# Four-layer graph network on one core: wide bf16 matmuls added to the fourth and fifth pass, a VectorE update cut in thirds

### What does this kernel compute?

```python
x = layernorm(x + gru(x, scatter_add(relu([x[src], x[dst], w] @ W1.T + b1) @ W2.T + b2, dst)))   # layer 0
x = layernorm(x + x @ w0.T + b0 + neighbour_sums(x @ w1.T + b1))                                 # layer 1, both directions
x = layernorm(x + relu([x, mean_at_dst(relu([x[src], x[dst]] @ Wm + bm))] @ Wu + bu))            # layer 2
x = layernorm(x + gelu(((1 + eps) * x + sum_at_dst(gelu([x[src], attr] @ Wm + bm))) @ Wu + bu))  # layer 3
# the GRU of layer 0:
#   r = sigmoid(i_r + h_r); z = sigmoid(i_z + h_z); n = tanh(i_n + r * h_n); (1 - z) * n + z * x
```

### What was edited?

Two things. TensorE gets extra matmuls of a bf16 bias row by ones, 512 columns wide, into a PSUM bank that the next bias matmul starts afresh: 20 as pass 3 and 20 as pass 4 begins (after a wait for the last scatter of the pass before), and one ahead of each update chunk of both passes, three per block in pass 3 and one in pass 4. In pass 1, VectorE's three instructions of the gate update become nine of 256 columns, set between other work in another order.

```diff
+WARM = 20
...
-        diff_done = event("diff_done", {1: 1})
-        zd_done = event("zd_done", {1: 1})
+        diff_done = event("diff_done", {1: 3})
+        zd_done = event("zd_done", {1: 3})
...
-        y_done = event("y_done", {1: 1, 2: 1, 3: 3, 4: 1})
+        y_done = event("y_done", {1: 3, 2: 1, 3: 3, 4: 1})
...
+            def keep_warm(c, n):
+
+                for _ in range(n):
+                    pe.matmul(pG[:, c, :], ones65[:, :], bias_of("gru"), start=True, stop=True)
+
             def update_chunk(ph, b, k):
...
                     per = D if ph == 3 else 2 * D
+                    if ph > 2:
+                        keep_warm(g0, 1)
                     pe.matmul(pG[:, g0, 0:n * D], ones65[:, :], bias_of(name, n * D), start=True, stop=False)
...
                 def body(s, ph=ph, f=NORM_SKEW[ph]):
+                    if first(s) and ph == 3:
+                        pe.wait_ge(dst_added, 32 * PAIRS * 3)
+                        keep_warm(0, WARM)
...
             def body4(s):
                 if first(s):
+                    pe.wait_ge(dst_added, 32 * PAIRS * 4)
+                    keep_warm(0, WARM)
                     transpose_chunk(4, s, 0)
...
+            def minus_x(b, k):
+
+                if k == 0:
+                    dve.wait_ge(tanh_done.sem, tanh_done.at(1, b))
+                    dve.wait_ge(in_rows.sem(b), in_rows.at(1, b))
+                dve.tensor_tensor(groups(diff[b.p], k * CH, CH), groups(act_n[b.p], k * CH, CH), x_of(1, b, k * CH, CH),
+                                  ALU.subtract).then_inc(diff_done.sem, 1)
+
+            def times_z(b, k):
+
+                dve.wait_ge(diff_done.sem, diff_done.at(1, b, k))
+                v = groups(diff[b.p], k * CH, CH)
+                dve.tensor_tensor(v, groups(gates[b.p], k * CH, CH, 2 * D)[:, :, D:2 * D], v, ALU.mult
+                                  ).then_inc(zd_done.sem, 1)
+
+            def plus_2x(b, k):
+
+                dve.wait_ge(zd_done.sem, zd_done.at(1, b, k))
+                if k == 0:
+                    y_free(1, b)
+                dve.scalar_tensor_tensor(groups(y[b.q], k * CH, CH), x_of(1, b, k * CH, CH), 2.0,
+                                         groups(diff[b.p], k * CH, CH), ALU.mult, ALU.add).then_inc(y_done.sem, 1)
+
             def body1(s):
...
                 if s.real:
                     plus_n(s, 0)
+                if h.real:
+                    minus_x(h, 0)
                 newton_steps(1, m, 2, 3)
                 if s.real:
                     plus_n(s, 1)
+                if h.real:
+                    minus_x(h, 1)
                 newton_steps(1, m, 3, 4)
+                if f.real:
+                    square_sums(1, f)
                 if h.real:
-                    dve.wait_ge(tanh_done.sem, tanh_done.at(1, h))
-                    dve.wait_ge(in_rows.sem(h), in_rows.at(1, h))
-                    dve.tensor_tensor(groups(diff[h.p], 0, G), groups(act_n[h.p], 0, G), x_of(1, h, 0, G), ALU.subtract
-                                      ).then_inc(diff_done.sem, 1)
+                    minus_x(h, 2)
                 newton_steps(1, m, 4, 5)
                 if h.real:
-
-                    dve.wait_ge(diff_done.sem, diff_done.at(1, h))
-                    dve.tensor_tensor(groups(diff[h.p], 0, G), groups(gates[h.p], 0, G, 2 * D)[:, :, D:2 * D],
-                                      groups(diff[h.p], 0, G), ALU.mult).then_inc(zd_done.sem, 1)
+                    times_z(h, 0)
                 newton_steps(1, m, 5, 6)
                 if h.real:
-
-                    dve.wait_ge(zd_done.sem, zd_done.at(1, h))
-                    y_free(1, h)
-                    dve.scalar_tensor_tensor(groups(y[h.q], 0, G), x_of(1, h, 0, G), 2.0, groups(diff[h.p], 0, G), ALU.mult, ALU.add
-                                             ).then_inc(y_done.sem, 1)
+                    times_z(h, 1)
                 newton_steps(1, m, 6, 7)
                 if s.real:
                     times_r(s, 2)
+                if h.real:
+                    times_z(h, 2)
                 newton_steps(1, m, 7, 8)
                 if s.real:
                     plus_n(s, 2)
+                if h.real:
+                    plus_2x(h, 0)
                 newton_steps(1, m, 8, 9)
-                if f.real:
-                    square_sums(1, f)
-                newton_steps(1, m, 9, 10)
                 if h.real:
+                    plus_2x(h, 1)
+                newton_steps(1, m, 9, 12)
+                scale(1, m)
+                if h.real:
+                    plus_2x(h, 2)
                     row_sums(1, h)
-                newton_steps(1, m, 10, 11)
                 if (s - 5).real:
                     build_same(1, s - 5)
-                newton_steps(1, m, 11, 12)
                 if h.real:
                     center(1, h)
-                scale(1, m)
```

More of the change, by code:

```diff
@@ L849, in gate_chunk @@
                 if (b - 2).real:
-                    act.wait_ge(zd_done.sem, zd_done.at(1, b - 2))
+                    act.wait_ge(zd_done.sem, zd_done.at(1, b - 2, 2))
                 c = bank(1, b, k)
@@ L858, in tanh @@
                 if (b - 2).real:
-                    act.wait_ge(diff_done.sem, diff_done.at(1, b - 2))
+                    act.wait_ge(diff_done.sem, diff_done.at(1, b - 2, 2))
                 act.activation(act_n[b.p][:, :], pre_n[b.p][:, :], ACT.Tanh).then_inc(tanh_done.sem, 1)
```

### What did one profiled run look like?

The page is one execution under the profiler, slowest core; times in us unless marked ns, Lnnn a source line. Parts: engine busy times, 40 slices in busy tenths (PEclk is TensorE's granted clock), DMA queues, the critical chain, the costliest instruction groups (busy, mean ns, idle before and its releaser), DMA issues. The chain is left out here.

```text
span 4326.9 us, 74708 instructions
## 1 busy us (share of the span) xinstructions
PE 3090.7 (71%) x16758; PEld 2516.5 (58%) x16758; DVE 2909.4 (67%) x7208; ACT 1626.3 (38%) x4024; POOL 2986.1 (69%) x2361
## 2 busy tenths in 40 slices
PE   2666666568888888878866666666659998885554
PEld 1444444356666666666655555555558997774443
DVE  3444444347777777767757666666658679996998
ACT  0111111134444444444433232222224334444998
POOL 6777777757878888878877777777757558872000
PEclk9999999999999999999977777776767559996887
DMA  9455554456666666666658787777757568874665
GB/s 343 126 129 133 132 135 118 116 96 140 132 134 137 141 140 134 135 130 136 136 109 270 215 226 212 221 220 222 210 121 170 123 138 185 186 171 127 215 217 179
DMA packets 887069, 709.69 MB, mean 164 GB/s; under 512 B 607177, under 2 KB 683182, under 8 KB 886978
## 3 DMA queue, kind: packets, MB, share of 16 engines
q1 hardware_dynamic: 694870, 592.56, 45.6%
q0 software_dynamic: 185024, 90.27, 17.9%
q10 hardware_dynamic: 7084, 25.91, 1.5%
HBM read 406.14 MB, written 302.27 MB: 164 GB/s over the span
## 5 line engine op out<-in xcount | busy, mean ns | idle before, releaser
L595 POOL DMA_INDIRECT sums<-summed,s_rows x784 | 1273.2, 1624 | 456.1 <-issue 274.7
L562 POOL DMA_INDIRECT rows<-sums,g_rows x980 | 993.9, 1014 | 313.5 <-issue 280.4
L675 PE MATMUL pT<-ident,rows 128*128 128x128 f32 x3136 | 604.9, 312 | 239.8 <-DMA rows<-sums,g_rows 143.0
L844 ACT COPY xt<-pT 128x512 f32<-128x512 f32 (+1 forms) x980 | 487.0, 497 | 428.9 <-PE pT L675 419.3
L693 PE MATMUL pG<-w_gru,xt 128*128 128x256 f32 x2352 | 642.9, 397 | 0.0
L675 PEld LDWEIGHTS pT<-ident,rows 128*128 128x128 f32 x3136 | 443.5, 174 | 283.0 <-DMA rows<-sums,g_rows 169.1
L693 PEld LDWEIGHTS pG<-w_gru,xt 128*128 128x128 f32 x2352 | 473.2, 201 | 100.2 <-issue 9.3
L1048 DVE TENSOR_TENSOR same<-keyr,pD 128x512 f32<-128x512 int32 (+1 forms) x392 | 214.5, 547 | 455.9 <-PE pG L764 445.2
L698 PE MATMUL pG<-bias,ones 65*128 65x256 bf16 (+2 forms) x686 | 235.5, 343 | 373.7 <-ACT xt L844 367.4
L562 POOL DMA_INDIRECT rows<-x,g_rows x392 | 380.7, 971 | 120.8 <-issue 101.8
L700 PE MATMUL pG<-w_u,xt 128*128 128x64 f32 (+1 forms) x2744 | 436.8, 309 | 0.0
(11 more groups left out here) (129 smaller groups left out, 6230.5 us busy)
## 6 DMA issues: line engine op xcount, KB each, us to landing
x_nodes<-xn SPq DMA_DIRECT2D x294, 256.0 KB
rows<-x_nodes SPq DMA_DIRECT2D x294, 256.0 KB
keyr<-key_rows SPq DMA_DIRECT2D x196, 256.0 KB
sums<-zeros SPq DMA_DIRECT2D x98, 512.0 KB, 4.2
rows<-sums SPq DMA_DIRECT2D x196, 256.0 KB
rows<-sums SPq DMA_DIRECT2D x98, 512.0 KB
sums<-zeros SPq DMA_DIRECT2D x98, 260.0 KB, 3.8
rows<-sums SPq DMA_DIRECT2D x98, 260.0 KB
```

The source lines that it names most:

```text
L562: pool.indirect_dma_start(to[:, 0, :], None, src, bass.IndirectOffsetOnAxis(g_rows[:, b.c, col:col + 1], 0)).then_inc(done.sem(b), 16)
L595: pool.indirect_dma_start(dst, bass.IndirectOffsetOnAxis(s_rows[:, b.c, col:col + 1], 0), summed[b.q][:, at:at + n], None, compute_op=ALU. ...
L675: t = pe.transpose(pT[:, c, i * P:(i + 1) * P], rows[b.q][:, at:at + P], ident[:, :])
L844: act.copy(xt[c][:, 0:n], pT[:, c, 0:n]).then_inc(t_copied.sem, 1)
```

### What were the times without the change?

| | before |
|---|---|
| median of 3 runs | 4481.4 us (4304.64, 4481.4, 4544.09) |
| the profiled execution's own time | 4328.66 us |
| its span | 4326.9 us |
| its mean granted TensorE clock | 0.866 |
| busy: PE, DVE, ACT, POOL | 3090.7, 2909.4, 1626.3, 2986.1 us (71, 67, 38, 69%) |

### What did the forecast say?

The prediction took GpSimd's indirect DMAs to bound pass 1, TensorE's clock pass 3, and VectorE and ScalarE to be over 92% busy in pass 4. Its sum was 4329 - 36 - 20 = 4273 us; expected 4275, between 4225 and 4380.

### Faster or slower?

New time over old: 1.0856, so slower.

The changed kernel took 4672.0 us (median of 4 runs, 4643.5 to 4692.7), the kernel before 4393.0 us beside it (4298.8 to 4544.1): 1.0856 of it, 95% interval 1.0756 to 1.0957. The ratio is between undisturbed runs; for the kernel before that leaves out those in which TensorE's clock was low for longer, so it is larger than the ratio of the medians, 1.064. The profiled execution after took 4676.8 us, at a mean granted clock of 0.782 where it was 0.866 before.

The account below looks back on a forecast made before the run.

Parts of the forecast that it names:

- If the extra work holds the clock, the 70 us come back.: Pass 3: about 27.5 blocks at the low level cost 2.55 us each, 70 us, regained if extra matmuls hold the clock.
- The rival: Pass 3: clock falls anyway, wide matmuls take 0.60 us each, a block 10.9 us; pass grows 356 us to 4685; slower 0.08.
- The spread of the times before as the share of pass 3 at the low level.: Pass 3: the median before, 153 us above the profiled run, was read as 60 more blocks at the low level.
- the 36 predicted: Pass 3: net gain of 36 us, the 70 us regained less 34 us for the extra matmuls.
- A block at full clock may take 6.87 us, 34 us in all.: Pass 3: three wide matmuls at 405 ns add 1.2 us to TensorE's 5.65 of 6.52 us; 34 us over 98 blocks.
- at most 20 us: Pass 4: VectorE and ScalarE busy over 92% at clock 0.85; holding it gives at most 6% of 390 us, say 20.
- 0 us: Pass 1: GpSimd's indirect DMAs set the pace and VectorE has time to spare, so six more, shorter instructions per block change nothing.
- The 20 at each start.: Starts of passes 3 and 4: the 20 matmuls lie beside the first loads and cost 2 or 3 us.

### Why was the prediction wrong?

The main cause: the extra matmul put ahead of every update (the filler, for short) runs over 65 of 128 rows, the first number in the profile's `65*128`. Over 65 rows it did not hold TensorE's clock in pass 3, and at the low level of the clock it costs its time in full, 1.31 us for the three of a block. With a bf16 filler over 128 rows of data the kernel took 4263.5 us, with it over 65 rows of the same data 4661.8 us; nothing else in the program differed, and the kernel before took 4383.1 and 4460.8 us beside them. The changed kernel, with 65 rows of ones and a bias row, took 4672.0 us.

**"If the extra work holds the clock, the 70 us come back."** This is the step that failed. The 70 us are what the prediction put on the part of pass 3 that the profiled execution before spent at the low level, and it took the clock for a matter of whether TensorE has work. The trace before already spoke against that, and the row was in front of me: from 3400 to 3500 us TensorE was busy 100.00 of 100 us, at 0.50. It was not for want of work that the clock stayed low there. The kernel after then ran its whole pass 3, 1080 us, at 0.50, busy 100 of 100 us in each stretch from 3200 to 4100 us, and at the start of the pass 20 wide matmuls back to back took 8.71 us without any change of the clock. The Trainium skill, "TensorE: Matmul & The Clock Gate", Part 1, says that the default state is throttled and that "activity releases the throttle". In these stretches being busy did not release it. The two runs that differ in rows alone show what the difference was here: 0.50 with 65 rows in nearly all of pass 3, 1.00 with 128. Why the rows count stays open. So does why the clock falls: each of the six falls inside pass 3, over five traces, came within 2 us of a wait of TensorE of 0.73 to 1.20 us, but four waits of 0.72 to 1.14 us in these and the fp32 trace brought none.

**The price if it failed came out nearly right.** The rival worked out in the prediction, three matmuls of 0.60 us at the low level on top of the low block, 10.9 us per block and 4685 us in all, is nearly what happened: 10.67 us per block and 4672 us. It came out right partly by luck, by errors that cancel. A block at the low level without the filler is 9.36 us, measured over a pass that was low from end to end, not 9.07 (the last 11 us of the stretch that gave 9.07 were already at the full level), and a filler adds 0.44 us, not 0.60: in the trace matmuls overlap, and the durations in the rows are longer than the distance from start to start. Outside pass 3 the rival had nothing, and there 40 us of gain in pass 1 stand against 60 us of loss in pass 4. The right rival had a chance of 0.08.

**The split of pass 3's 334 us.** With the thirds alone, and pass 3 low throughout, the pass took 953.7 us: the low level by itself is worth 208 us over the profiled run before, in which it was low for about 240 us. The remaining 126 us, 1079.6 less 953.7, are the fillers' own time (98 blocks at 1.31 us are 128). With the 42 us that they add to pass 4 this is most of the 183 us by which the changed kernel, at 4672.0, lies above the thirds alone at 4488.9. That the pass can fall to the low level needs nothing of the change: it fell in the kernel before. Whether the 65 row filler, or the thirds, make it stay low longer is not shown; the times are in favour of it. None of the 12 executions with 65 row fillers ahead of every update, over three kernels, was under 4600 us; of the 8 executions with the thirds but without those fillers one took 4255.1 us, and the kernel before reached 4277.1 us on another chip.

**The spread of the times before as the share of pass 3 at the low level.** This held as far as it was tested. With the clock held by the filler over 128 rows, 11 executions lay within 1.2% (4225.7 to 4277.9 us), where the kernel before ranged from 4277.1 to 4493.0 beside them, at mean granted clocks of 0.883 and 0.812 for these two; that the difference lies in pass 3 was read from a trace for one execution only. The 4263.5 us are within 12 us of the 4275 that were predicted for a clock that is held, and that is luck in part. In the profiled execution, the fastest of the 11, pass 3 gave 73 us, twice the 36 predicted, with fillers that cost nothing there; pass 1 gave 32 that were put at 0, and pass 4 lost 4 where 20 were hoped for. The 70 us for the clock itself were sized about rightly, and the means to hold it was not right.

**"A block at full clock may take 6.87 us, 34 us in all."** The prediction put three fillers at 0.405 us each on top of TensorE's busy time in a block. That is too large for bf16. With the filler over 128 rows a block took 6.41 us. A filler's duration is 383 ns, but the next matmul starts 0.22 us after its start, so three cost TensorE 0.66 us and fit beside VectorE, which is at 96.68 of 100 us. An fp32 filler of 256 columns took a block to 6.93 us.

**Pass 4, "at most 20 us" of gain.** It lost 60 us. The prediction read from VectorE's and ScalarE's 92% that the clock is worth little here and put the filler's own time at nothing. Here is the kernel before at the low level (start, us), and under it the kernel after at the same level:

```profile
4125.26 0.61 PE L698 MATMUL pG<-bias,ones 65*128 65x512 bf16 x1 [1.33 <-ACT xt L844]
4125.66 1.91 PE L700 MATMUL pG<-w_u,xt 128*128 128x128 f32 x8
4127.36 1.06 PE L675 MATMUL pT<-ident,rows 128*128 128x128 f32 x4
4129.75 0.61 PE L698 MATMUL pG<-bias,ones 65*128 65x512 bf16 x1 [1.33 <-ACT xt L844]
```

```profile
4507.90 0.60 PE L682 MATMUL pG<-bias,ones 65*128 65x512 bf16 x1 [1.33 <-ACT xt L857]
4508.30 0.63 PE L706 MATMUL pG<-bias,ones 65*128 65x512 bf16 x1
4508.73 1.92 PE L708 MATMUL pG<-w_u,xt 128*128 128x128 f32 x8
4510.44 1.06 PE L676 MATMUL pT<-ident,rows 128*128 128x128 f32 x4
4512.82 0.61 PE L682 MATMUL pG<-bias,ones 65*128 65x512 bf16 x1 [1.32 <-ACT xt L857]
```

At the low level pass 4 is a ring: the bias, the update, the transposes, then a wait for ScalarE's copy of them, and again. A block is 4.49 us before and 4.92 after, and the 0.43 between are one filler, set into the ring behind the wait; 98 of them are the 42 us by which the pass is longer than with the thirds alone (404.5 us). The clock's mean in this pass fell besides, from 0.85 to 0.67 in the stretches shown. With the bf16 filler over 128 rows the clock was 1.00 and the pass took 390.6 us, no less than the 386.7 of before. With the fp32 one over 128 rows the clock was not held in this pass, 0.74 in a stretch of 100 us, and it took 455.1 us.

**The thirds, "0 us".** They took 40 us off pass 1 (1357.6 to 1317.9 us; with the thirds alone 1323.0). The prediction was right that GpSimd fills the pass, and wrong that VectorE's instructions cannot matter to it: GpSimd's own instructions became shorter, a gather 1055 to 1016 ns, the source side's scatter 1737 to 1670, together about 28 us over 98 blocks at four gathers and two such scatters each. The cut and the new order came together in every run, so which of them did it is open. The Trainium skill, "SBUF — State Buffer", "Who interferes with whom", has a rule that may fit: a VectorE instruction with two inputs in SBUF contends with a GpSimd instruction that reads SBUF. The same section also says that in a probe `tensor_tensor`, one such instruction, did not stall DMA, so whether the rule covers these gathers is open too. The instructions that were cut have two such inputs and took 0.95 to 0.96 us each; that they were what lengthened GpSimd's is not tested by any run here.

**The 20 at each start.** They cost little, as said: the first transposes start 8.5 us after the first load of pass 3 where they started 7.2 us after it.

### What carries over to other kernels?

Read the granted clock beside the busy share: where TensorE is at 100% and 0.50, as here in pass 3, it does not lack work, and more work over few rows only lengthened the stretch. Try a filler meant to hold the clock over all 128 rows first: here 128 against 65 rows of the same bf16 matmul were 4263.5 against 4661.8 us. Look at each pass by itself: the fp32 filler over 128 rows held the clock in pass 3 and not in pass 4. And price a filler for the case that it fails: at the low level TensorE had no time to spare, so every one of them showed in full.

### What did the runs show of the hardware?

- With a bf16 matmul over 65 rows ahead of every update the granted clock was at 0.50 for the last 1025 us of pass 3, with TensorE busy 100% of nearly all of it; it had been at 1.00 for 24 us before, up to a wait of 0.90 us. With the same over 128 rows, or an fp32 one over 128 rows, it was at 1.00 for nearly all of that pass, and a wait of 0.88 us cost the first of them 4 us at 0.50. In pass 4 the bf16 one over 128 rows was at 1.00 and the fp32 one at 0.74. Rows between 65 and 128 were not tried, nor zeros over 128 rows.
- Pass 3, mostly fp32 matmuls of 64 columns and fp32 transposes, has two speeds that each last for hundreds of microseconds: 6.52 us per block at 1.00, with TensorE 87% busy, and 9.36 us at 0.50, with TensorE 100% busy. It fell from the first to the second inside one loop of the program.
- VectorE instructions of 256 columns in place of 768 went with GpSimd indirect DMAs 4% shorter (1055 to 1016 and 1737 to 1670 ns). They were also in another order, and no run separates the two.
